# An attention and mixing block on 8 cores: part copies shared with ScalarE, maxima placed by products, doubled steps later, the query's values turned

## The chip, the cores and the metric

The kernel runs on all 8 cores of one Trainium2 chip. Every core runs the same program on its own share: one sequence of the four, and half of its query positions, so that no core waits for another. The metric is the device time in microseconds of the slowest core.

## What is computed

The input is `x` of shape (4, 1024, 128). Two blocks with residual follow on each other, cut here to what matters:

```python
def attn(x, W_qkv, W_out):                    # 16 heads of 8 features
    qkv = einsum('bsd,ndh->bnsh', x, W_qkv)
    q, k, v = split(qkv, 3, axis=-1)
    a = softmax(einsum('bnqh,bnkh->bnqk', q, k) * 8 ** -0.5 + causal_mask)
    out = einsum('bnqk,bnkh->bnqh', a, v)
    out = out.reshape(B, -1, S)               # 128 rows of 1024: head and query mixed
    return einsum('bds,nhd->bsd', out, W_out)

def ffn(x, W_r, W_k, W_v, mu_r, mu_k):        # x_prev is x shifted by one position
    xr = mu_r * x + (1 - mu_r) * x_prev
    xk = mu_k * x + (1 - mu_k) * x_prev
    return sigmoid(xr @ W_r.T) * (square(relu(xk @ W_k.T)) @ W_v.T)

x = x + attn(layernorm(x), W_qkv, W_out)
x = x + ffn(layernorm(x), W_r, W_k, W_v, mu_r, mu_k)
```

The shift by one position means that a core needs one position more than its own: the result of the attention block for the query just before its first. The texts call it the single query, or the query before.

## The kernel before

**Split numbers.** Queries and keys are float32, and the products that score them run in bfloat16. Each number is therefore split into three bfloat16 parts (`hi`, `mid`, `lo`), and all nine products of parts are stacked as 72 rows (`PRODUCT_ROWS`) of the tensors `qa` and `ka`, with 8 mask rows behind them. From row 96 (`MAX_ROW`) `qa` holds three more rows, the parts of the negative maximum of each query's scores; in `ka` the rows opposite are ones. One product of 128 rows thus gives score minus maximum.

**Filling `qa` and `ka`.** Heads 0 and 1 are placed by selection products on TensorE (`place`, tile `sels`) and copied from PSUM by ScalarE and VectorE (`copy_placed`). The other 14 heads are filled by DMAs from `q_parts` and `k_parts` into every ninth row: for each batch of heads (`BATCHES`: 2 to 9, then 10 to 15) two mask loads and 18 part copies, (side, part n, place m), all issued by SyncE's queue. The first chunk of pair 1 waits for the whole of the first batch (semaphore `qk_in[0]`).

**Two passes.** Heads are worked in 8 pairs. The first pass takes 9 chunks of 512 scores a pair, query by row, and VectorE reduces each to maxima (`reduce_chunk`); after the ninth, `whole_max` gives the pair's maximum, and GpSimd splits it in three (`split_max`, four instructions). TensorE turns it into rows (`transpose_max`), ScalarE copies them (`copy_max`), and two DMAs put them into `qa` (`place_max`), from SyncE's queue, or from ScalarE's for pair 1. For pair 0 it is done without a DMA: 16 small products place the rows, 8 into PSUM tile `shared` and 8 into `acc`, from where ScalarE copies one head's and VectorE the other's. The second pass takes 9 chunks (steps) a pair: TensorE multiplies, ScalarE exponentiates (`probs`), GpSimd masks the diagonal. Every few steps a set of TensorE products adds probabilities times values into `acc` (`values(u, k)`); one unit `u` is four heads, and `OUT` turns its result.

**Order.** There is no scheduler: each engine runs its own queue in program order, and semaphores join them. `FILL` gives TensorE's order ahead of step 0, with `AHEAD` first-pass chunks in it. Then each step n has second-pass chunk n, the first-pass chunks of `FP_AT[n]` (two in the steps of `WIDENED_AT`, else one), and the events: `MAXp`, `OUTu`, a set, or a part of the work for the single query (`BEFORE`). First and second pass have three PSUM banks each.

**The single query.** `do_before` on TensorE and `work_on_before` on VectorE compute it beside the rest: scores of all heads in two halves (`scores 0`, `scores 1`), their maximum and bias on VectorE, two exponentials on ScalarE (`b_probs`), transposes in two steps with a ScalarE copy each (`b_probsT`), then `values`, eight float32 products, from which VectorE picks each head's own. Late in the kernel follow a product that gives value and sum as columns (`column`), and mean and variance of the feature column (`mean`, `variance`), each one small product.

## Time and profile before

| | |
|---|---|
| time of the kernel, median of 3 runs | 114.26 us (114.13 to 114.94) |
| time of the profiled execution | 114.12 us |
| its span, first to last instruction, slowest core | 111.9 us |
| spans of the 8 cores | 111.5 to 111.9 us |
| TensorE busy | 97.9 us, 87% of the span |
| VectorE, ScalarE, GpSimd busy | 74.1, 56.9, 52.5 us |
| mean granted TensorE clock | 0.995 to 1.000 on every core |

The profile is one execution on the slowest core. What runs around the span, 2.2 us, belongs to the time. In its rows PE is TensorE's products, PEld its weight loads, DVE VectorE, ACT ScalarE, POOL GpSimd, and SPq and ACTq the issuing of DMAs by SyncE and ScalarE. A busy share says little by itself here, since all engines share each stage: the chain of waits tells which of them the end depends on.

### The profile page before, as it was taken

To read this page: it belongs to the slowest core of one execution; us is meant where nothing else is said; L and a number is where in the kernel's file an instruction comes from. 1 tells how busy PE (TensorE), PEld (TensorE's weight loads), DVE (VectorE), ACT (ScalarE), POOL (GpSimd) and SP (SyncE) were. 2 spreads that over 40 slices of the span, in tenths; PEclk is the share of its full clock that TensorE was granted. 3 is DMA by queue.
4 is the path that set the end of the run, shared out by engine and by line. 5 is a ranking of instruction groups with operands and counts; after the bars stand their busy time and mean duration, and the time that the engine had idled before them with its cause. 6 is when DMAs were issued, how large, how long until landed. Compare 5 with 4: busy or idle time off the path is not lost.

```text
span 111.9 us, 3026 instructions; the slowest of 8 cores (111.5 to 111.9 us)
## 1 busy us (share of the span) xinstructions
PE 97.9 (87%) x1167; PEld 61.6 (55%) x1167; DVE 74.1 (66%) x180; ACT 56.9 (51%) x112; POOL 52.5 (47%) x154
## 2 busy tenths in 40 slices
PE   4998996897688997999977999978999989799960
PEld 4997552273145753555645545635654734599750
DVE  5974697995799869888795788795720300372650
ACT  4013652513336656666774666593566986201530
POOL 6689189924002525635752355674583464114000
PEclk9999999999999999999999999999999999999999
DMA  2892424444343322000000000000000000000002
GB/s 89 211 221 94 70 73 152 122 153 137 61 104 101 123 87 66 7 1 0 8 3 1 7 0 0 2 6 2 0 6 0 2 6 0 0 6 0 3 0 94
DMA packets 4599, 5.65 MB, mean 50 GB/s; under 512 B 1154, under 2 KB 2930, under 8 KB 4586
## 3 DMA queue, kind: packets, MB, share of 16 engines
q1 hardware_dynamic: 4532, 5.46, 18.1%
q8 instruction: 9, 0.15, 0.6%
q14 instruction: 4, 0.03, 0.1%
q10 hardware_dynamic: 54, 0.01, 0.0%
HBM read 2.07 MB, written 0.26 MB: 21 GB/s over the span
## 4 chain that ended last, share of the span: by engine, by line
PE 66%; DVE 15%; ACT 8%; issue 6%; POOL 2%; DVEq 0%; ACTq 0%; POOLq 0%
PE acc L1028 16%; PE scores L1059 13%; PE scores L926 9%; PE shared L863 7%; DVE part_max L724 7%; PE scores L863 5%; PE shared L1037 4%; ACT probs L618 3%; DVE rest L693 2%; PE acc L984 2%; PE scores L903 1%; ACT oT L609 1%; PE scores L934 1%; PE acc L977 1%; DVE k_parts L695 1%
## 5 line engine op out<-in xcount | busy, mean ns | idle before, releaser
L618 ACT ACTIVATE probs<-scores 128x512 f32<-128x512 f32 x72 | 39.6, 600 | 21.5 <-PE scores L1059 21.4
L724 DVE TENSOR_REDUCE part_max<-scores 128x1 f32<-128x512 f32 (+1 forms) x72 | 45.2, 683 | 7.2 <-PE scores L934 4.5
L514 POOL TENSOR_SCALAR_AFFINE_SELECT probs<-probs 128x128 f32<-128x128 f32 (+1 forms) x72 | 19.8, 281 | 33.0 <-ACT probs L618 32.8
L926 PE MATMUL scores<-ka,qa 128*64 128x512 bf16 (+3 forms) x192 | 26.9, 329 | 3.6 <-DVE part_max L724 2.1
L1059 PE MATMUL scores<-qa,ka 128*64 128x512 bf16 (+7 forms) x256 | 27.2, 291 | 0.0
L1028 PE MATMUL acc<-probs,va 128*32 128x512 f32 (+7 forms) x256 | 19.4, 413 | 0.4 <-ACT probs L618 0.4
L1059 PEld LDWEIGHTS scores<-qa,ka 128*64 128x64 bf16 x256 | 11.1, 109 | 9.3 <-ACT probs L618 5.6
L926 PEld LDWEIGHTS scores<-ka,qa 128*64 128x64 bf16 x192 | 10.0, 109 | 10.9 <-DVE part_max L724 6.1
L1028 PEld LDWEIGHTS acc<-probs,va 128*32 128x32 f32 x256 | 6.6, 108 | 8.7 <-issue 5.0
L863 PE MATMUL shared<-ident 128*128 128x128 f32 x44 | 7.6, 356 | 1.6 <-POOL ident L424 1.6
L934 PE MATMUL scores<-later_own,ident_b 128*64 128x128 bf16 (+1 forms) x80 | 8.8, 208 | 0.0
L863 PEld LDWEIGHTS shared<-ident 128*128 128x128 f32 x44 | 7.4, 269 | 1.6 <-POOL ident L424 1.6
L1037 PE MATMUL shared<-out_sel,oT 128*64 128x20 f32 x128 | 4.5, 213 | 2.0 <-ACT max_rows L548 1.2
L432 POOL TENSOR_TENSOR rstd<-var_eps,minus_half 128x4 f32<-128x4 f32 x3 | 3.0, 1017 | 6.2 <-DVE var_eps L663 6.2
L1037 PEld LDWEIGHTS shared<-out_sel,oT 128*64 128x64 f32 x128 | 4.1, 138 | 3.2 <-ACT max_rows L548 1.8
L863 PE MATMUL scores<-ident 128*128 128x128 f32 x48 | 5.9, 279 | 0.0
L863 PEld LDWEIGHTS scores<-ident 128*128 128x128 f32 x48 | 5.5, 192 | 0.1
L441 POOL MEMSET ka<- 64x3072 f32 x2 | 5.3, 2652 | 0.1
L934 PEld LDWEIGHTS scores<-later_own,ident_b 128*64 128x64 bf16 x80 | 4.9, 110 | 0.4
L747 DVE RECIPROCAL inv<-shared 128x32 f32<-128x32 f32 x4 | 1.4, 358 | 5.2 <-PE shared L1037 5.2
L813 DVE SCALAR_TENSOR_TENSOR x1T<-b_cols,cst 128x1 f32<-128x1 f32 x1 | 0.2, 222 | 6.1 <-POOL b_cols L538 6.1
L561 ACT ACTIVATE xn<-x,shift,rstd 128x128 f32<-128x128 f32 x2 | 1.0, 496 | 5.8 <-DVE shift L667 5.8
(146 smaller groups left out, 118.9 us busy)
## 6 DMA issues: line engine op xcount, KB each, us to landing
ka<-k_parts SPq DMA_DIRECT2D x9, 128.0 KB
ka<-k_parts SPq DMA_DIRECT2D x9, 96.0 KB
qa<-q_parts SPq DMA_DIRECT2D x9, 64.0 KB
x<-x_keys SPq DMA_DIRECT2D x2, 256.0 KB, 3.3
qa<-q_parts SPq DMA_DIRECT2D x9, 48.0 KB
wr<-w_rest SPq DMA_DIRECT2D x1, 256.0 KB
x<-x_own SPq DMA_DIRECT2D x1, 256.0 KB, 4.0
out_x<-y SPq DMA_DIRECT2D x2, 128.0 KB, 2.0
```

Source lines behind the costliest of these rows:

```text
L432: g.tensor_tensor(rstd[:, cols], var_eps[:, cols], minus_half[:, cols], ALU.pow).then_inc(rstd_ready, 1)
L441: g.memset(rows[64:128, first:end, :].bitcast(F32), fill).then_inc(cleared_by_pool, 1)
L514: g.affine_select(out=cols, in_=cols, compare_op=ALU.is_ge, fill=0.0, base=OWN, pattern=[[0, len(places)], [1, P]], channel_multiplier=-1) ...
L618: s.activation(probs[:, n % PSLOTS, :], banks_of_second[BANK_OF[n]][:, :], ACT.Exp, scale=SCALE).then_inc(exp_done, 1)
L693: v.tensor_tensor(rest[:, n, :], bank[:, :], dst[:, 0, cols], ALU.subtract).then_inc(rest_done, 1)
L724: v.reduce_max(dst, src, AX.X).then_inc(s1_read, 1)
L863: mm(bank[:, 0:128], ident[:, :], ident[:, :], start=True, stop=True)
L926: last = mm(bank[P * e:P * e + P, at:at + n], qa[:, 2 * p + e, P * j:P * j + P], ka[:, 2 * p + e, k0:k0 + n], start=at == 0, stop=not ends)
L934: last = mm(places[P * e:P * e + P, :, :], ident_b[:, 0:P], later_own[:, :].unsqueeze(1).broadcast_to([128, len(ends), P]), start=False, s ...
L1028: last = mm(acc[VW * h:VW * h + VW, q0:q0 + count], va[:, GH * u + h, i, :], probs[:, n % PSLOTS, at:at + count], start=k == 0, stop=k == ...
L1037: last = mm(shared[P * e:P * e + P, at:at + GH * OUT_COLS], oT[:, j, :], out_sel[:, u, e, j, :, :].rearrange("p n c -> p (n c)"), start=Tr ...
L1059: last = mm(banks_of_second[BANK_OF[n]][P * e:P * e + P, at:at + count], ka[:, h, k0:k0 + P], qa[:, h, q0:q0 + count], start=True, stop=True)
```

## The change

- ScalarE issues five of the first batch's 18 part copies: all three of the keys' middle part, two of the three of their low part. SyncE's queue no longer waits for the first maximum's copy ahead of the second batch.
- The maxima of pairs 0 and 1 are both placed by 16 small products (`place_max_directly`), all into `shared`, at rows 96 and 64, and both copies are made by ScalarE. Pair 1's event is at step 7, where it was at step 4, and its two DMAs are gone.
- `AHEAD` is 12, where it was 14, and seven later steps bring two first-pass chunks (2, 5, 9 to 13) instead of five early ones (0, 2, 4, 6, 8). From step 13 on both orders are the same.
- In `FILL`, both halves of the single query's scores come before the second value projection; the first of them before chunk 8.
- The single query's values are turned: `b_probsT` is the stationary operand, `b_values` the moving one, the result 128 x 32. VectorE picks and sums them in two instructions, and the product `column` is gone; its vector work is done at step 55. The transposes come one step later, `mean` and `variance` two steps earlier.

```diff
-AHEAD = 14
-WIDENED_AT = range(0, 10, 2)
+AHEAD = 12
+WIDENED_AT = 2, 5, 9, 10, 11, 12, 13
+MAX_DIRECT = 2
+DIRECT_AT = 7
+COPIED_BY_ACT = (1, 1, 0), (1, 1, 1), (1, 1, 2), (1, 2, 1), (1, 2, 2)
...
-        + [("first", f) for f in range(4, CHUNKS)] + ["values", ("before", 0), "max", ("before", 1)]
-        + [("first", f) for f in range(CHUNKS, AHEAD)])
+        + [("first", f) for f in range(4, 8)] + [("before", 0), ("first", 8), ("before", 1), "values", ("first", 9), "max"]
+        + [("first", f) for f in range(10, AHEAD)])
...
-BEFORE = {0: "transpose 0", 2: "transpose 1", 5: "values", LATE: "column", LATE + 4: "mean", LATE + 8: "variance"}
+BEFORE = {1: "transpose 0", 3: "transpose 1", 5: "values", LATE + 2: "mean", LATE + 6: "variance"}
...
+        def copy_part(eng, r, side, n, m):
+
+            first, end = BATCHES[r]
+            at = PARTS * m + n if side else PARTS * n + m
+            eng.dma_start((qa, ka)[side][at:PRODUCT_ROWS:PARTS * PARTS, first:end, :],
+                          (q_parts, k_parts)[side][H * first:H * end, n, :]).then_inc(qk_in[r], 16)
...
             for r, (first, end) in enumerate(BATCHES):
                 sp.wait_ge(cleared_by_pool, 2 * (r + 1))
-                if r:
-                    sp.wait_ge(shared_read, reads("MAX0"))
...
             def copy_max(p):
-                if p >= 3:
+                if p < MAX_DIRECT:
+                    for e, row in enumerate(DIRECT_ROWS):
+                        evacuate_shared(f"MAX{p}", qa[MAX_ROW:MAX_ROW + PARTS, 2 * p + e, :],
+                                        shared[row:row + PARTS, :]).then_inc((direct_placed, shared_read)[e], 1)
+                    return
...
             for b in range(len(placed)):
                 if b not in by_dve:
                     copy_placed(b)
+                if b == 2:
+                    act.wait_ge(cleared_by_pool, 2)
+                    act.wait_ge(mid_ready, 3)
+                    for m in range(PARTS):
+                        copy_part(act, 0, 1, 1, m)
+            act.wait_ge(last_lo_ready, 1)
+            for m in range(1, PARTS):
+                copy_part(act, 0, 1, 2, m)
...
                 elif what == "values":
-                    v.tensor_tensor(b_out[:, :], acc[0:VW, 0:128], head_of_sum, ALU.mult).then_inc(b_by_dve, 1)
...
+                    v.tensor_tensor(b_picked[:, :], acc[:, 0:VW], own_head, ALU.mult).then_inc(b_by_dve, 1)
+                    wait_before(dve, "picked")
+                    v.tensor_reduce(b_pair[:, :], b_picked[:, :].rearrange("p (n v) -> p v n", v=2), AX.X,
+                                    ALU.add).then_inc(b_by_dve, 1)
...
+            def place_max_directly(p):
+
+                wait_shared(pe, f"MAX{p}")
+                pe.wait_ge(max_split, p + 1)
                 for j in range(T):
-                    for e, bank in enumerate((shared, acc)):
...
+                    for e, row in enumerate(DIRECT_ROWS):
+                        last = mm(shared[row:row + PARTS, P * j:P * j + P],
+                                  max_parts[:, p % 2, j:PARTS * T:T], ident_b[:, P * e:P * e + P], start=True, stop=True)
...
-                        last = mm(acc[0:VW, 0:128], b_values[:, i, :], b_probsT[:, i, :], start=i == 0, stop=i == T - 1)
+                        last = mm(acc[:, 0:VW], b_probsT[:, i, :], b_values[:, i, :], start=i == 0, stop=i == T - 1)
                     return last
-                if what == "column":
-                    wait_before(pe, "out")
-                    pe.wait_ge(s1_read, STEPS)
-                    return mm(bank1[2][:, 0:2], b_out[:, :], value_or_sum, start=True, stop=True)
...
                 if n % CHUNKS == 0:
                     p = n // CHUNKS
-                    if p == 0:
-                        pe.wait_ge(shared_read, reads("MAX0"))
-                        pe.wait_ge(first_max_placed, 1)
+                    if p < MAX_DIRECT:
+                        pe.wait_ge(direct_placed, p + 1)
                     else:
                         pe.wait_ge(max_in[p % 2], max_copies(p))
+                elif n // CHUNKS < MAX_DIRECT and n % CHUNKS == 1:
+                    pe.wait_ge(shared_read, reads(f"MAX{n // CHUNKS}"))
```

TensorE's queue at the end of `FILL`, before: `scores1_n` are the first pass's banks, `scores2_n` the second's, which also take the single query's scores (from `q_blocks` and `masks_before`).

```order
L926 MATMUL scores1_2<-ka,qa 64x384 x2
L926 MATMUL scores1_2<-ka,qa 64x128 x2
L934 MATMUL scores1_2<-later_own,ident_b 64x2x64 x2
L888 MATMUL acc<-w,xT 128x128 x4
L966 MATMUL scores2_1<-k_whole,q_blocks 128x512
L967 MATMUL scores2_1<-masks_before 128x512
L952 MATMUL shared<-ident_b,max_parts 3x64
L952 MATMUL acc<-ident_b,max_parts 3x64
...
L966 MATMUL scores2_2<-k_whole,q_blocks 128x512
L967 MATMUL scores2_2<-masks_before 128x512
L926 MATMUL scores1_0<-ka,qa 64x512 x2
```

The same place now, up to step 0's product:

```order
L991 MATMUL scores2_1<-k_whole,q_blocks 128x512
L992 MATMUL scores2_1<-masks_before 128x512
L952 MATMUL scores1_2<-ka,qa 64x384 x2
L952 MATMUL scores1_2<-ka,qa 64x128 x2
L960 MATMUL scores1_2<-later_own,ident_b 64x2x64 x2
L991 MATMUL scores2_2<-k_whole,q_blocks 128x512
L992 MATMUL scores2_2<-masks_before 128x512
L914 MATMUL acc<-w,xT 128x128 x4
L952 MATMUL scores1_0<-ka,qa 64x512 x2
L977 MATMUL shared<-ident_b,max_parts 3x64 x16
L952 MATMUL scores1_1<-ka,qa 64x512 x2
L1082 MATMUL scores2_0<-qa,ka 64x512 x2
```

Chunk 8 stands behind the first half of the query's scores, the value projection and the first maximum behind the second half, and two first-pass chunks between the maximum and step 0, where there were five.

ScalarE's queue from the placed heads to the first exponentials, before:

```order
L580 ACTIVATE qa<-scores_2 72x512
L580 ACTIVATE ka<-scores_1 72x512
L580 ACTIVATE ka<-scores_2 72x512
L591 ACTIVATE w_sum_col<-shared 128x1
L592 ACTIVATE w_sum<-shared 128x128
L584 ACTIVATE va<-acc 128x4x16x8 x2
L548 ACTIVATE qa<-shared 3x512
L600 ACTIVATE b_probs<-scores_1,b_bias 128x512
L600 ACTIVATE b_probs<-scores_2,b_bias 128x512
L618 ACTIVATE probs<-scores_0 128x512
```

And now:

```order
L596 ACTIVATE qa<-scores_2 72x512
L383 DMA ka<-k_parts 8x8x1024 x3
L596 ACTIVATE ka<-scores_1 72x512
L596 ACTIVATE ka<-scores_2 72x512
L383 DMA ka<-k_parts 8x8x1024 x2
L615 ACTIVATE w_sum_col<-shared 128x1
L616 ACTIVATE w_sum<-shared 128x128
L600 ACTIVATE va<-acc 128x4x16x8 x2
L561 ACTIVATE qa<-shared 3x512 x2
L623 ACTIVATE b_probs<-scores_1,b_bias 128x512
L623 ACTIVATE b_probs<-scores_2,b_bias 128x512
L641 ACTIVATE probs<-scores_0 128x512
```

Three DMAs stand ahead of the last two placed copies, two behind them, and the maximum has two copies.

TensorE's queue around steps 55 to 57, before (`L989` is `column`, `L942` the transpose of pair 7's maximum):

```order
L1059 MATMUL scores2_1<-qa,ka 64x512 x2
L989 MATMUL scores1_2<-cst,b_out 128x2
L1059 MATMUL scores1_0<-qa,ka 64x448 x2
L1059 MATMUL scores1_0<-qa,ka 64x64 x2
L942 MATMUL shared<-ident_b,max_parts 64x128
L1028 MATMUL acc<-probs,va 32x320 x4
```

And now:

```order
L1082 MATMUL scores2_1<-qa,ka 64x512 x2
L1082 MATMUL scores1_0<-qa,ka 64x448 x2
L1082 MATMUL scores1_0<-qa,ka 64x64 x2
L968 MATMUL shared<-ident_b,max_parts 64x128
L1050 MATMUL acc<-probs,va 32x320 x4
L1050 MATMUL acc<-probs,va 32x192 x4
```

The column's product is gone, and nothing takes its place between the two steps.

## Rows read from the trace of the kernel before

**Rows 1.** Busy time by stretch: PE, PEld, DVE, ACT, POOL, clock, DMA share, GB/s

```profile
30.00:45.00 15.00, 12.92 (x146) 7.72 (x148) 13.54 (x29) 9.07 (x18) 4.77 (x21) 1.00 0.34 93
45.00:60.00 15.00, 13.82 (x203) 7.58 (x197) 12.95 (x26) 10.83 (x23) 8.65 (x36) 1.00 0.02 4
```

**Rows 2.** Chain of waits, 19 to 46 us: start, us, what

```profile
28.82 0.70 DVE b_max L764
...
32.80 0.59 PE acc L977 x4
...
37.60 1.86 PE acc L984 x16
...
42.80 0.36 DVE q_max L735 x3
...
45.05 0.22 PE scores L1059 x4
...
45.52 0.55 PE acc L1028
```

**Rows 3.** Timeline of the fill: start, us, engine, line, names, shapes, count, [idle before]

```profile
19.19 5.92 DVE L724 TENSOR_REDUCE part_max<-scores 128x1 f32<-128x512 f32 x9 [0.58 <-POOL va L465]
...
23.38 0.41 PE L926 MATMUL scores<-ka,qa 128*64 128x384 bf16 x4 [0.23 <-DVE part_max L724]
...
23.77 1.16 PE L888 MATMUL acc<-w,xT 128*128 128x128 f32 x8
...
24.77 1.02 PE L966 MATMUL scores<-k_whole,q_blocks 128*128 128x512 f32 x2
...
25.72 0.39 PE L967 MATMUL scores<-masks_before 8*128 8x512 bf16 x1
...
29.80 5.52 DVE L724 TENSOR_REDUCE part_max<-scores 128x1 f32<-128x512 f32 x9
```

**Rows 4.** ScalarE's and SyncE's queues: timeline, and the source view of line 369

```profile
20.10 0.59 ACT L580 ACTIVATE ka<-scores 72x512 bf16<-72x512 f32 x1 [2.43 <-PE scores L903]
...
21.42 0.59 ACT L580 ACTIVATE ka<-scores 72x512 bf16<-72x512 f32 x1 [0.73 <-PE scores L903]
...
24.01 2.10 SPq L407 DMA_DIRECT2D ka<-k_parts  x3
...
28.74 0.84 PE L926 MATMUL scores<-ka,qa 128*64 128x512 bf16 x6
...
L369 ACTq DMA_DIRECT2D qa<-max_rows x2: 734/970/1207, 38.2 to 39.5; - x2
```

**Rows 5.** Timeline of ScalarE: the query's exponentials, steps 0 and 6 to 8

```profile
29.92 1.27 ACT L600 ACTIVATE b_probs<-scores,b_bias 128x512 f32<-128x512 f32 x2 [1.88 <-DVE b_bias L769]
...
31.83 0.60 ACT L618 ACTIVATE probs<-scores 128x512 f32<-128x512 f32 x1 [0.64 <-PE scores L1059]
...
40.24 1.58 ACT L618 ACTIVATE probs<-scores 128x512 f32<-128x512 f32 x3 [2.06 <-PE scores L1059]
```

**Rows 6.** Timeline of weight loads: 128 columns for 1 and 8 moving, 64 for 20

```profile
14.12 0.30 PEld L1000 LDWEIGHTS shared<-ones,wr 128*128 128x128 f32 x2
...
14.35 0.30 PEld L1001 LDWEIGHTS shared<-xT,w 128*128 128x128 f32 x2
...
59.96 1.01 PEld L1037 LDWEIGHTS shared<-out_sel,oT 128*64 128x64 f32 x32 [0.89 <-ACT max_rows L548]
```

**Rows 7.** Timeline of VectorE behind the query's values

```profile
40.09 1.29 DVE L724 TENSOR_REDUCE part_max<-scores 128x1 f32<-128x512 f32 x2 [1.39 <-PE scores L934]
...
41.30 0.27 DVE L771 TENSOR_TENSOR b_out<-acc,cst 32x128 f32<-32x128 f32 x1
```

**Rows 8.** Timeline at steps 55 and 56

```profile
83.00 0.38 PE L989 MATMUL scores<-cst,b_out 32*128 32x2 f32 x2
...
83.28 0.20 POOL L504 TENSOR_TENSOR max_parts<-max_rest,max_parts 128x8 bf16<-128x8 f32 x1
...
83.62 0.22 PE L942 MATMUL shared<-ident_b,max_parts 128*64 128x128 bf16 x1
```

More of the change, by code:

```diff
@@ L42 @@
 MAX_ROW = 96
+DIRECT_ROWS = 96, 64
 VW = 32
@@ L103 @@
 OUT_COLS = 5
+OWN_HEAD, HAS_BEFORE, LATER, PICKS = 128, 128 + VW, 128 + VW + 1, 128 + VW + 1 + P
+CONSTS = PICKS + 2 * GH * OUT_COLS
 WEIGH_AT = 10, 21, 44, 50
@@ L325, in build @@
         by_dve = (1, 3)
-        before_by_dve = ("max 0", "max 1", "max", "bias", "out", "over the sum", "features", "x1", "less its mean",
+        before_by_dve = ("max 0", "max 1", "max", "bias", "picked", "out", "over the sum", "features", "x1", "less its mean",
                          "squares", "variance")
@@ L360, in max_copies @@
         def max_copies(p):
-            return 32 * (p // 2 + p % 2)
+            return 32 * (p // 2)
         def place_max(eng, p):
@@ L399, in _ @@
                     for side in range(2):
+                        if r == 0 and all((side, n, m) in COPIED_BY_ACT for m in range(PARTS)):
+                            continue
                         if r == 0 and n < 2:
@@ L404, in _ @@
                         for m in range(PARTS):
-                            at = PARTS * m + n if side else PARTS * n + m
-                            src = (q_parts, k_parts)[side]
-                            sp.dma_start((qa, ka)[side][at:PRODUCT_ROWS:PARTS * PARTS, first:end, :],
-                                         src[H * first:H * end, n, :]).then_inc(qk_in[r], 16)
-            for p in range(MAX_BY_SYNC, PAIRS):
+                            if r or (side, n, m) not in COPIED_BY_ACT:
+                                copy_part(sp, r, side, n, m)
+            for p in range(MAX_DIRECT, PAIRS):
                 place_max(sp, p)
@@ L627, in _ @@
                     read_acc(ACC_AT[n])
-                name = EVENTS.get(n - 1, "")
-                if name.startswith("MAX"):
+                name = EVENTS.get(n if n == DIRECT_AT else n - 1, "")
+                if name.startswith("MAX") and (name != "MAX1" or n == DIRECT_AT):
                     copy_max(int(name[3]))
@@ L757, in column, with column_of_before @@
                 return b_cols[:, k:k + 1]
+            def column_of_before():
+                wait_before(dve, "out")
+                v.reciprocal(column(0), b_pair[:, 1:2]).then_inc(b_by_dve, 1)
+                wait_before(dve, "over the sum")
+                dve.wait_ge(w_sum_ready, 1)
+                v.scalar_tensor_tensor(column(1), b_pair[:, 0:1], column(0), w_sum_col[:, :], ALU.mult,
+                                       ALU.mult).then_inc(b_by_dve, 1)
+                wait_before(dve, "features")
+                v.tensor_tensor(column(2), column(1), before_col[:, :], ALU.add).then_inc(b_by_dve, 1)
             def work_on_before(what):
@@ L809, in _ @@
                     work_on_before(name)
+                if n == LATE:
+                    column_of_before()
             dve.wait_ge(b_rstd_ready, 1)
@@ L1022, in values @@
                 elif k == 0:
-                    wait_before(pe, "out")
+                    wait_before(pe, "picked")
                 for piece in range(1 if k in (0, SETS - 1) else 2):
@@ L1065, in events @@
                 name = EVENTS.get(n, "")
-                if name.startswith("MAX"):
+                if name == "MAX1":
+                    place_max_directly(1)
+                elif name.startswith("MAX"):
                     transpose_max(int(name[3]))
@@ L1163 @@
     before_rows = np.zeros((T, 128 + S), bf16)
-    consts = np.zeros((128, 2 * 128 + 3 + P + 2 * GH * OUT_COLS), np.float32)
+    consts = np.zeros((128, CONSTS), np.float32)
     for n in range(N):
```

56 lines of the change are left out of this document (18 added, 38 removed).

## The prediction

> **What bounds the kernel now.** I read the busy times by stretch first [rows 1]. From 30 to 45 us VectorE is busy 13.5 of 15 us and TensorE 12.9; from 45 to 60 us TensorE has 13.8 of 15. The chain of waits [rows 2] says the same in order: maxima on VectorE, the single query's values on TensorE for 1.86 us, maxima again, and at 45.5 us the first set of probabilities times values. Behind it TensorE hands work to itself until the tail. So whatever brings that first set forward should bring the end forward by as much, and the question for each edit is where that mark goes. I write f0 to f71 for the first-pass chunks, nine a pair, and step n for the n-th second-pass chunk. Both kernels have issued f0 to f32 when the first set starts: 14 ahead and 19 in steps 0 to 13, now 12 ahead and 21 in the same steps. VectorE's sum up to there is the same, so only its start and its idle time can move the mark.
>
> **The fill: f8, the query's scores, the values.** VectorE reduces f0 to f8 without a gap, 19.19 to 25.11 us, 0.66 each [rows 3]. f8 was issued at 23.38; now the first half of the query's scores goes ahead of it. That half runs from 24.77 to 26.11 [rows 3], with its first weight load ahead 1.45 us, and can start behind f7, at about 23.0, so it is done by 24.5; f8 then ends at 24.85, where VectorE is free at 24.45. It loses 0.4. In return the second half runs from 24.65 to 26.1, where its maximum was started at 28.82 [rows 2]. VectorE: f8 to 25.5, the pair's maximum (0.36, rows 2) to 25.9, both score maxima (0.7 each) to 27.15, bias to 27.5. The last part is as before: 28.82 for the second maximum, 29.80 for f9 [rows 2, 3]. So f9 is reduced from 27.5 instead of 29.8: **2.25 us earlier**. TensorE by then: second value projection 26.1 to 27.2 (1.16, rows 3), f9 to 27.5, 16 placing products to 27.95, f10, f11.
>
> **Part copies.** SP's last three issues end at 26.11, 0.70 each [rows 4]. f9 started at 28.74 [rows 4], right behind the query's scores, so the copies had landed at most 2.6 us behind their last issue; for an f9 at 27.1 that would be no proof. Five issues go to ScalarE. Its only own ones took 0.73 and 1.21 us [rows 4]. Three fall in its 2.43 us of idle time before 20.10 [rows 4], from 17.7: 2.1 to 3.6 us. I take one at 1.2 and two at 0.73, 2.7, which is 0.3 too long and is swallowed because the next copy comes only at 21.42. Two more run 22.0 to 24.0 at most, and the value copy behind them ends by 24.9, wanted at 26. SP is done with the batch at about 22.6, ScalarE by 24.0, and with the 2.6 the data are there by 26.6: 0.5 us of room for f9, or more. The second batch starts 5 us earlier on SP; its rows are wanted at f45, so it costs nothing.
>
> First the row: with SP issuing copies for most of 30 to 45 us the DMA engines are busy for a share of 0.34 [rows 1], so two issuers find free engines. In "DMA: Bandwidth & Descriptors" (Issuing engines are not separate DMA queues) the Trainium skill says that issuing from several engines saves only sequencer time, as all share the same 16 DMA engines. By that the transfers could pile up; at 0.34 there is room for twice the traffic, and the sum stays; (E) below is the other way.
>
> **ScalarE takes over as the clock of the first steps.** It now makes both placing copies (0.59 each, as its other copies of 512 columns, rows 4; VectorE made one). One after another: second value copy 27.2 to 27.8, wait for the products, copies 28.0 to 29.1, the query's two exponentials 0.64 each (1.27 for two, rows 5) to 30.35, step 0's exponential at **30.35** against 31.83: 1.5 earlier, not 2.25. Step 1's products need the first of the query's exponentials, as before, and start at 29.9. On TensorE I count 0.22 for a chunk of either pass, 0.28 with its masks, and 0.6 for a four-block transpose [rows 2]; ScalarE has 0.50 to 0.55 between starts of back-to-back exponentials (three in 1.58, rows 5). Now steps 0, 1, 3, 4, 6, 7, 8 bring one chunk each, 2 and 5 two. VectorE, at 0.61 a chunk (nine in 5.52, rows 3), is then fed at: f12 29.4, f13 30.6, f14 31.65, f15 31.95, f16 32.5, f17 34.0 (behind the second transpose, which waits for ScalarE's copy at 32.6), f18 34.3, f19 34.7. It goes idle 0.4 before f13, 0.45 before f14, 0.5 before f17, 0.25 in smaller pieces: **1.6 us** lost, where before it lost nothing from 29.8 to 38.7, where the 1.39 ahead of 40.09 begin [rows 7].
>
> **The turned values.** They start at 35.05 (second transposed copy ends 34.9). Before: eight products of 128 moving columns, 16 float32 passes at 0.115, 1.86 us. Now the 128 columns are the weights and 32 columns move. With one and with eight moving columns behind 128x128 float32 weights the second load starts 0.11 behind the first (two loads of 0.19 span 0.30), and from the first load of the one group to the first of the next are 0.23 (14.12 to 14.35), again two passes [rows 6]. So 16 x 0.115 = 1.84: **nothing saved**. Bounds: 0.5 us if the pace were that of 64 weight columns (32 loads in 1.01, rows 6), 3.0 at 0.19 a pass (two in 0.38, rows 8). I take 1.85, since those two groups have these weights and even fewer moving columns.
>
> In "TensorE: Matmul & The Clock Gate" (LDWEIGHTS) the Trainium skill times a weight load by its columns, not its rows; 128 columns come to 0.107 there, and the turned form would cost 16 x 0.107 = 1.7, also no gain. The same page (The mechanism) says that a load overlaps running products only in another row group; by that a pass would cost its product on top, 0.03 for 32 columns, and the turned form 16 x 0.137 = 2.2, 0.3 more than the sum has. In rows 6 a pass with eight moving columns takes no more than one with a single column, so I leave it out.
>
> VectorE finishes f19 at 36.25 and gets f20 at 37.55: 1.3 idle, as 1.39 before [rows 7]. Taking out the picked values is now two instructions; the one took 0.27 [rows 7], I count 0.45 for the two with the wait between, 0.2 more.
>
> **The second direct placing.** Pair 1's sixteen products are issued at 37.8 (its maximum is read by 35.1, and POOL's four instructions, 0.20 each as in rows 8, take 1.1 with their gaps, so it isn't late), cost TensorE 0.6 instead of 0.22, and ScalarE copies twice after step 7's exponential, 38.45 to 39.55. Step 9 needs the first, so it starts at 39.2; step 10 the second. f22 was issued ahead of step 9 and f23 lands at 39.85, exactly when VectorE has finished f22. No idle here, but no cover either: each 0.1 that ScalarE is later costs 0.1. What goes: two DMAs of ScalarE beside idle time.
>
> **The mark.** VectorE takes f21 from 38.6 without gaps through the doubled steps 9 to 13: f26 done 42.4, maximum to 42.7, f29 at 44.55. f32 is issued when f29 is read, 44.67, and the first set starts at 45.0 against 45.5. By the other account: 2.25 - 1.6 (fed too slowly) + 0.1 (1.39 to 1.3) - 0.2 (picking) = 0.55. **Gain 0.5.** Pair 2's maximum passes TensorE at 44.0, one step later than before and five steps ahead of its use, which takes over 4 us.
>
> **Late.** One product for the column goes, 0.31 us at 83.0 [rows 8]. But pair 7's maximum comes next, and POOL's last split instruction ended at 83.48, 0.14 before it was issued at 83.62 [rows 8]. Without the column TensorE waits there for POOL: 0. The mean two steps earlier puts 0.3 ahead of step 58's products, the variance 0.3 ahead of a wait for the output copy; between -0.2 and +0.2, I take 0.
>
> **Sum.** The profiled execution took 114.12 us with a span of 111.9, 2.2 around it; the median is 0.14 above. 111.9 - 0.5 = 111.4, with 2.2 113.6, on the median **113.7**.
>
> **Rivals.** (A) Turned values at the price of narrow weights: 0.5 instead of 1.85, and the 1.3 of idle time is gone: 112.4. For it: four times fewer moving columns. Against: rows 6. Chance 0.12. (B) The first steps don't starve VectorE; the 1.6 isn't lost: 112.1. Against: ScalarE's row of instructions from 27.2 has no gap. Chance 0.10. (C) ScalarE's issues all cost 1.2, 3.6 for three: the placed copies end 0.5 late, f5 and all behind it by 0.5: 114.2. For it: 1.21 is one of two samples. Chance 0.17. (D) Slower: the chain products - exponential - copy - transpose decides steps 0 to 6 alone. Before, step 0's exponential was at 31.83 and step 6's at 40.24 [rows 5], 8.4 us; I count 7.0, since VectorE held TensorE up there. If the round trip held it up, the 8.4 stay: 113.7 + 1.4 = 115.1. It turns into a loss when these steps take over 7.5 us. Against: between 30 and 39 us VectorE had no gap. Chance 0.09. (E) The copies land after 27.1 all the same, because the second batch shares the engines: f9 at about 28, 114.2. Chance 0.05.
>
> **Numbers.** Forecast 0.47, within 0.5 of 113.7 by the unknown copies and issue times. The range reaches past A below and most of the way to D above: 112.3 to 114.9, leaving out B in part and D. A measurement of this kernel tells about 1% from no change (113.1 and 115.4). Faster by more: A, B and 0.05 of the forecast, 0.27; slower by more: the far half of D, 0.05; the rest 0.68.
>
> **What the changed profile would show.** f9's reduction at 27.5, step 0's exponential at 30.3, values in 1.8 to 1.9 us, TensorE's first set at 45.0, and from there all rows 0.5 earlier. Wrong would be: values under 1 us (A), VectorE without gaps from 27.5 to 35 (B), the ScalarE copy at 20.1 moved past 21 (C), over 7.5 us from step 0's exponential to step 6's (D).

## The result and the profile after

| | before | after |
|---|---|---|
| median of 14 runs each | 114.31 us | 116.15 us |
| ratio to before, 95% interval | | 1.0086 [1.0048, 1.0124] |
| time of the profiled execution | 114.12 us | 115.15 us |
| its span, slowest core | 111.9 us | 113.3 us |
| spans of the 8 cores | 111.5 to 111.9 us | 111.9 to 113.3 us |

The changed kernel is slower, where 0.5 us of gain was forecast. The ratio leaves out executions in which a whole die ran at a lower clock, as happens with either kernel, and those over 1.5% above the kernel's fastest (three of after); the medians contain them, and "undisturbed" below means an execution without such a die.

The spread over the cores is the first thing to see: 0.4 us before, 1.4 us now. Something that differs from core to core has come onto the path. The chain of waits of the slowest core, core 7, names it (start, us, what):

```profile
22.68 0.67 SPq L383
23.36 0.04 issue
23.40 5.50 DMA ka<-k_parts
28.91 0.14 issue
29.04 0.41 PE scores L952 x2
29.45 0.35 PE shared L977 x16
29.82 0.59 ACT qa L561
...
36.97 1.94 PE acc L1009 x16
...
46.89 0.99 PE acc L1050 x8
```

Before, this stretch of the chain was maxima on VectorE [rows 2]. Now it runs through SyncE's issues and one part copy, which lands 5.5 us after its issue began, and then through f9 (`PE scores L952`). The timeline of both queues and of f9 on the same core:

```profile
15.71 2.10 SPq L383 DMA_DIRECT2D ka<-k_parts  x3
...
17.45 2.92 ACTq L383 DMA_DIRECT2D ka<-k_parts  x3
17.85 5.50 SPq L383 DMA_DIRECT2D qa<-q_parts  x6
...
21.73 1.40 ACTq L383 DMA_DIRECT2D ka<-k_parts  x2
...
23.40 1.30 SPq L383 DMA_DIRECT2D ka<-k_parts  x1
...
24.74 1.14 SPq L400 DMA_DIRECT2D ka<-key_rows  x1
...
29.04 0.41 PE L952 MATMUL scores<-ka,qa 128*64 128x512 bf16 x2 [1.36 <-DMA ka<-k_parts]
```

Three issues of SyncE took 2.10 us as long as it was alone, 0.70 each as in [rows 4]. The six that ran beside ScalarE's took 5.50, or 0.92 each, and the last one 1.30, though ScalarE's last had ended at 23.13. SyncE was done with the batch at 24.70, where 22.6 was forecast, and began the second batch at once. The bracket in the last row is TensorE's wait: 1.36 us for the first batch. f9 waited on every core, 0.30, 1.34, 0.34, 1.05, 1.08, 0.62, 0.52 and 1.36 us on cores 0 to 7.

VectorE on core 7, behind that:

```profile
29.48 2.56 DVE L747 TENSOR_REDUCE part_max<-scores 128x1 f32<-128x512 f32 x4 [1.58 <-PE scores L952]
32.57 0.69 DVE L747 TENSOR_REDUCE part_max<-scores 128x1 f32<-128x512 f32 x1 [0.53 <-PE scores L960]
33.75 1.89 DVE L747 TENSOR_REDUCE part_max<-scores 128x1 f32<-128x512 f32 x3 [0.49 <-PE scores L960]
36.01 0.69 DVE L747 TENSOR_REDUCE part_max<-scores 128x8 f32<-128x512 f32 x1 [0.38 <-PE scores L960]
...
39.51 0.69 DVE L747 TENSOR_REDUCE part_max<-scores 128x1 f32<-128x512 f32 x1 [1.23 <-PE scores L952]
40.12 0.18 DVE L804 TENSOR_TENSOR b_picked<-acc,cst 128x32 f32<-128x32 f32 x1
40.33 0.19 DVE L806 TENSOR_REDUCE b_pair<-b_picked 128x2 f32<-128x32 f32 x1
```

f9 is reduced from 29.48, where 27.5 was forecast. The gaps of 0.53, 0.49 and 0.38 us and the one of 1.23 behind the values are those that the prediction counted (0.4, 0.45 and 0.5, and 1.3).

TensorE around steps 55 to 61, where `L968` is the transpose of pair 7's maximum and `L1015` mean and variance, answers to [rows 8]:

```profile
84.99 0.22 PE L968 MATMUL shared<-ident_b,max_parts 128*64 128x128 bf16 x1 [0.33 <-POOL max_parts L517]
...
86.47 0.38 PE L1015 MATMUL scores<-b_cols,ones 128*128 128x1 f32 x2
...
88.47 0.38 PE L1015 MATMUL scores<-b_cols,ones 128*128 128x1 f32 x2
```

Where the column's product was, TensorE now waits 0.33 us for GpSimd's split.

**One clock for all cores.** Every trace counts from its core's own first instruction, and from there the first keys take up to 1.0 us longer on one core than on another. So below I count from the moment when ScalarE starts to write the first keys into `k_parts` (11.3 to 12.3 us). The marks are starts in the timeline, which has the first set 0.07 us earlier than the chain (46.81 for 46.89). Before, the first set stood 33.85 us behind that moment and the last instruction on VectorE 97.3 to 97.4, on all cores alike. After: first set 33.85 to 34.90, last result 97.6 to 98.6. The cores of the short waits lost 0.2 us by the last result, those of the long ones 1.3.

### The profile page after: what moved, and what is told of

The parts are those of the page before. It is cut to its first block, busy times and chain, and to the rows that moved or that the text cites. A ratio compares the mean times of both kernels' runs of the same rounds, so it can differ in the third digit from the quotient of the medians.

```text
span 113.3 us, 3052 instructions; the slowest of 8 cores (111.9 to 113.3 us)
## 1 busy us (share of the span) xinstructions
PE 98.0 (87%) x1180; PEld 61.2 (54%) x1180; DVE 73.8 (65%) x180; ACT 58.4 (52%) x114; POOL 52.6 (46%) x154
## 4 chain that ended last, share of the span: by engine, by line
PE 53%; ACT 12%; DMA 8%; SPq 8%; issue 6%; DVE 5%; POOL 5%; DVEq 0%; ACTq 0%; POOLq 0%
PE acc L1050 14%; PE scores L1082 11%; SPq L383 8%; PE scores L952 7%; ACT probs L641 6%; PE scores L889 5%; DMA ka<-k_parts 5%; PE shared L1059 4%; DMA x<-x_keys 4%; PE acc L1009 2%; ACT qa L561 2%; DVE stats L677 1%; ACT oT L632 1%; PE acc L1002 1%; PE scores L960 1%
## 5 line engine op out<-in xcount | busy, mean ns | idle before, releaser
L747 DVE TENSOR_REDUCE part_max<-scores 128x1 f32<-128x512 f32 (+1 forms) x72 | 45.7, 684 | 10.3 <-PE scores L960 4.8
L527 POOL TENSOR_SCALAR_AFFINE_SELECT probs<-probs 128x128 f32<-128x128 f32 (+1 forms) x72 | 19.9, 281 | 32.7 <-ACT probs L641 32.5
L952 PE MATMUL scores<-ka,qa 128*64 128x512 bf16 (+3 forms) x192 | 27.0, 329 | 3.5 <-DMA ka<-k_parts 1.4
L952 PEld LDWEIGHTS scores<-ka,qa 128*64 128x64 bf16 x192 | 9.8, 109 | 9.6 <-issue 3.6
```

Of the source, the lines that this page charges most:

```text
L527: g.affine_select(out=cols, in_=cols, compare_op=ALU.is_ge, fill=0.0, base=OWN, pattern=[[0, len(places)], [1, P]], channel_multiplier=-1) ...
L747: v.reduce_max(dst, src, AX.X).then_inc(s1_read, 1)
L952: last = mm(bank[P * e:P * e + P, at:at + n], qa[:, 2 * p + e, P * j:P * j + P], ka[:, 2 * p + e, k0:k0 + n], start=at == 0, stop=not ends)
```

## Experiments

In the expectations "the first issue of a part copy of the keys" is the same moment. Here are the marks (first set, last result, both from that moment, on the cores at full clock) and TensorE's waits at f9. `e1_sp_waits` has too few undisturbed executions for a ratio.

| version | f9 waits, us | first set | last result | ratio |
|---|---|---|---|---|
| before | 0 | 33.84 to 33.87 | 97.3 to 97.4 | 1 |
| after | 0.30 to 1.36 | 33.85 to 34.90 | 97.6 to 98.6 | 1.0086 |
| `e1_sp_waits` | 0 to 0.29 | 33.46 to 33.83 | 97.2 to 97.6 | |
| `b1_old_no_wait` | 0.27 to 1.09 | 33.85 to 34.38 | 97.3 to 97.9 | 1.0118 |
| `b2_old_act_copies` | 0 | 33.83 to 33.85 | 97.3 to 97.4 | 0.9985 |
| `e6_wait_late` | 0 to 0.44 | 33.47 to 33.98 | 97.0 to 97.5 | 0.9972 |
| `e7_wait_late_max` | 0 | 33.42 to 33.43 | 96.9 | 0.9938 |
| `e8_wait_late_small` | 0 | 33.46 to 33.48 | 97.0 | 0.9947 |
| `e9_wide_early` | 0 to 0.23 | 32.75 to 33.05 | 96.2 to 96.6 | 0.9916 |
| `e10_all` | 0 | 32.70 to 32.72 | 96.2 | 0.9848 |

### Taking the second batch away from the first

`e1_sp_waits`: SyncE's wait is back.

```diff
                 sp.wait_ge(cleared_by_pool, 2 * (r + 1))
+                if r:
+                    sp.wait_ge(shared_read, reads("MAX0"))
```

> The changed kernel, with one part undone: SyncE's queue waits again for the first maximum's copy before it issues the second batch of loads. In the changed kernel chunk f9 waited 0.3 to 1.4 us for the first batch, on every core. Theory S (the second batch, issued right behind the first, takes DMA engines and issue time from it): the first batch lands 1 us or more earlier, the wait for it is gone or under 0.3 us on all cores, and the ratio to the kernel before falls from 1.009 to 0.998 to 1.001. Rival T (it is the two issuers, or the sheer amount of data, and the second batch has no part in it): f9 waits as long, ratio 1.008 to 1.010.

f9 waited 0, 0.29, 0, 0, 0.17 and 0 us on the six cores at full clock, and the last result came at 97.2 to 97.6. Two undisturbed executions took 114.19 and 114.87 us, two of before beside them 114.01 and 114.22. The loss is gone and hardly anything is gained: 0.1 us at the last result on the cores without a wait, though their first set comes 0.4 earlier (`e6_wait_late` shows where that goes). So the wait that the change removed was what kept the second batch out of the first one's way.

`b1_old_no_wait`: the kernel before without that wait, the same edit the other way round.

> The kernel before, with one edit: SyncE no longer waits ahead of the second batch. Theory S: the second batch's transfers share the engines with the last part copies of the first, which then land 1 to 3 us later than their 28.7 us, so f9, unhindered before, waits 1 to 2.5 us and the time rises by 1 to 2%. Rival (only two issuers at once make the delay): with a single issuer the order of the queue keeps the first batch ahead, f9 waits 0 and the ratio is 1.000.

115.38 us against 114.35, ratio 1.0118 [1.0068, 1.0168], on one issuer. On core 0:

```profile
23.99 2.10 SPq L405 DMA_DIRECT2D ka<-k_parts  x3
26.14 0.47 SPq L385 DMA_DIRECT2D ka<-key_rows  x1
26.66 0.33 SPq L385 DMA_DIRECT2D qa<-query_rows  x1
27.03 2.12 SPq L405 DMA_DIRECT2D qa<-q_parts  x3
...
29.85 0.84 PE L924 MATMUL scores<-ka,qa 128*64 128x512 bf16 x6 [1.09 <-DMA ka<-k_parts]
```

The batch is issued by 26.09 as before [rows 4], yet f9 starts 1.1 us later, at 29.85. The waits were 0.3 to 1.1 us on the eight cores, mostly below the 1 to 2.5 expected. The rival, that a single queue keeps the first batch ahead, falls. The ratio says more than the delay is worth: the last result came at most 0.5 us later than before, and the rest goes with a mean clock of about 0.98 on one to four cores in three of the four executions (more on this at `a_again`).

`b2_old_act_copies`: the kernel before, ScalarE issuing the five part copies, SyncE's wait kept (the diff is that of `copy_part`, `COPIED_BY_ACT` and ScalarE's queue in the change).

> The kernel before, with one edit: ScalarE issues the same five part copies, SyncE keeps its wait ahead of the second batch. Theory S: f9 was not waiting before, so the copies bring nothing here, and ScalarE's five issues lie in its idle time: ratio 0.998 to 1.002. Rival (ScalarE's issues hold up its placed copies, and with them f5 to f8): all behind them 0.3 to 1 us later, ratio 1.003 to 1.009.

113.99 us against 114.35, ratio 0.9985 [0.995, 1.002]: no difference. Its queues on core 0:

```profile
17.45 2.72 ACTq L376 DMA_DIRECT2D ka<-k_parts  x3
17.85 5.54 SPq L376 DMA_DIRECT2D qa<-q_parts  x6
...
21.73 1.40 ACTq L376 DMA_DIRECT2D ka<-k_parts  x2
...
23.43 0.67 SPq L376 DMA_DIRECT2D ka<-k_parts  x1
28.43 0.28 SPq L393 DMA_DIRECT2D ka<-key_rows  x1
...
29.02 0.84 PE L942 MATMUL scores<-ka,qa 128*64 128x512 bf16 x6
```

Here the second batch starts only at 28.43, and six of SyncE's issues still take 5.54 us. So two effects are apart now. With two issuers SyncE's issues are stretched; that costs room. The second batch delays the landing; that is most of what f9 waits for.

`e2_sp_alone`: the changed kernel, all 18 copies on SyncE, second batch right behind. ScalarE's lines that issued its five are out as well.

```diff
-COPIED_BY_ACT = (1, 1, 0), (1, 1, 1), (1, 1, 2), (1, 2, 1), (1, 2, 2)
+COPIED_BY_ACT = ()
```

> The changed kernel, with all 18 part copies of the first batch issued by SyncE again and none by ScalarE; the second batch still follows without a wait. SyncE's last part copy should be issued by 26.4 us. Theory S (the second batch's traffic delays the landing): the landing is 4 to 5 us behind that, f9 starts at 30 to 31, and the ratio rises to 1.015 to 1.025. Rival T (two issuers slow each other, so that the second one gains nothing): the landing is 2 to 2.6 us behind the last issue as before the change, f9 starts at 28.5 to 29.0, and the ratio is 1.005 to 1.010, as with five copies on ScalarE.

The one undisturbed execution took 118.66 us, against 114.01 and 114.22: 4%, twice what was expected. The waits at f9, 2.3 to 3.8 us, explain a part: f9 began 1.1 to 2.4 us later than before (28.74), at 29.8 to 31.1. Counted from the common moment it is 18.1 to 19.5 us, where `b1_old_no_wait`, also with one issuer, had 17.4 to 18.3. One thing that differs is a single long issue: on each core of `e2_sp_alone` one of the part copies took SyncE 1.06 to 1.98 us, with no other engine issuing. Why, I can't say. The rest is TensorE's clock; core 5 (busy times of PE, PEld, DVE, ACT, POOL, then clock, DMA share, GB/s):

```profile
26.00:30.00 4.00, 1.61 (x10) 1.06 (x9) 1.77 (x7) 0.60 (x1) 1.39 (x5) 1.00 0.44 133
30.00:34.00 4.00, 3.12 (x28) 1.19 (x30) 2.31 (x4) 2.13 (x4) 0.00 (x0) 0.50 0.43 116
34.00:38.00 4.00, 3.91 (x35) 2.17 (x35) 1.98 (x4) 2.64 (x6) 0.77 (x3) 0.65 0.33 103
38.00:42.00 4.00, 3.65 (x39) 2.84 (x39) 3.19 (x8) 1.80 (x4) 1.61 (x7) 1.00 0.35 108
```

TensorE was busy for 1.61 of the 4 us from 26 to 30; from 30 to 34 the granted clock was 0.50, the lower of its two levels (1.2 instead of 2.4 GHz). A four-block transpose took 1.12 us there, at 34.92, and 0.63 at 37.88. `a_again` shows the same in the changed kernel itself.

`a_again`: the changed kernel once more.

> The changed kernel once more, for the spread of its landing times. Theory S (two issuers and the second batch behind them delay the first batch's last copies): f9 waits 0.3 to 1.4 us for the first batch again, on every core, the first set stands 33.9 to 34.9 us behind the first issue of a part copy of the keys, and the end 97.7 to 98.7 behind it. If the waits in the profiled execution were a chance of that one execution (rival), at least half of the cores wait under 0.2.

f9 waited 0.5, 0.4, 1.7, 1.3, 1.2, 1.6, 1.9 and 0.9 us, so the first profile was no chance. The four executions took 114.99, 117.30, 117.56 and 117.61 us. On cores 2 and 5 the mean clock of the execution was 0.97 and the span 115.8 and 115.6 us, where the others had 112.1 to 113.6. Core 2:

```profile
26.00:30.00 4.00, 2.26 (x30) 1.59 (x31) 1.98 (x7) 0.62 (x2) 1.38 (x5) 1.00 0.49 128
30.00:34.00 4.00, 3.29 (x18) 1.29 (x16) 2.89 (x5) 3.39 (x6) 0.48 (x2) 0.61 0.34 109
34.00:38.00 4.00, 4.00 (x35) 2.39 (x36) 1.98 (x3) 1.68 (x3) 0.59 (x2) 0.54 0.34 102
38.00:42.00 4.00, 3.65 (x46) 2.90 (x42) 2.29 (x7) 1.85 (x4) 1.31 (x6) 1.00 0.20 64
```

Its first set came 37.6 us behind the common moment, where a core with about the same wait at full clock (core 6, 1.9 us) had 35.4: the fall of the clock cost about 2 us. It doesn't follow each long wait, and core 6 had been busy even less, 2.09 of the 4 us. Over all executions it shows as a second group of cores with a mean clock between 0.96 and 0.99:

| kernel | cores at 0.99 or more, median span | cores at 0.96 to 0.99, median span |
|---|---|---|
| after, 14 executions, less six cores of disturbed ones | 82, 112.7 us | 24, 114.45 us |
| before, 23 executions beside `a_again` | 172, 111.8 us | 12, 114.1 us |
| `e6` to `e10`, 40 executions | 320, 110.6 to 111.7 us | 0 |

The kernel before, in whose profile f9 waits for no copy, shows it too, on 12 of 184 cores against 24 of 106 in after. So it is more frequent with the waits, but they may not be its only occasion; no trace shows a core of before with the lower clock. The time is that of the slowest core, so one such core sets it. Of the eleven undisturbed executions of after, the four in which every core kept its clock took 114.95 to 115.39 us, the profiled one among them, and the seven in which one or more did not 115.26 to 117.97.

`e5_small_batch`: a first batch with fewer heads in the changed kernel.

```diff
-BATCHES = ((2, 10), (10, 16))
+BATCHES = ((2, 8), (8, 16))
```

> The changed kernel with the first batch cut from 8 heads to 6 (heads 2 to 7, then 8 to 15): as many DMAs, each of the first batch with three quarters of the bytes, those of the second with a third more. If the landing is set by the bytes in the way, the first batch lands 1 us or more earlier, f9 waits less than 0.3 us and the ratio is 0.998 to 1.002. If it is set by the time that issuing takes, which does not hang on the size, f9 waits as long as now and the ratio stays at 1.007 to 1.010.

f9 waited 0, 1.12, 0.20, 0.30, 0, 0.43, 0 and 0 us; the last result came at 97.2 to 97.7 on seven cores and at 98.4 on the one with 1.12. Its two undisturbed executions took 113.92 and 115.12 us. SyncE's six issues took 4.4 to 4.9 us instead of 5.3 to 5.9. Fewer bytes help the issues and the landing alike, though they don't free every core.

`e3_max_first`: the first maximum's sixteen products ahead of f9.

```diff
-..., ("before", 1), "values", ("first", 9), "max"]
+..., ("before", 1), "values", "max", ("first", 9)]
```

> The changed kernel with one pair of entries of the fill exchanged: the first maximum is placed before f9, not behind it. The wait for the first batch stays, but the placing copies, the query's exponentials and step 0 no longer stand behind it. If the loss is that ScalarE's row of work starts behind the landing (its exponential of step 0 at 32.2 on the slowest core), that exponential comes 0.8 to 1.3 us earlier and the ratio falls from 1.009 to 1.000 to 1.004. If it is VectorE that counts, which gets f9 only with the landing either way, the ratio stays at 1.007 to 1.010.

Not as expected: on the six cores with 0.98 or more of the clock f9 waited 1.6 to 2.3 us, longer than in after, and the only undisturbed execution took 115.53 us. f9 began 17.7 to 18.4 us behind the common moment, against 16.1 to 17.1 in after and 16.1 to 17.7 in `a_again`, so the spread seen so far doesn't cover it; whether the order or chance did it stays open. `e7_wait_late_max` below tries the same order where the landing is no question.

### What the rest of the change is worth

`e6_wait_late`: SyncE's wait back, and mean and variance two steps later, as before.

```diff
+                if r:
+                    sp.wait_ge(shared_read, reads("MAX0"))
...
-BEFORE = {1: "transpose 0", 3: "transpose 1", 5: "values", LATE + 2: "mean", LATE + 6: "variance"}
+BEFORE = {1: "transpose 0", 3: "transpose 1", 5: "values", LATE + 4: "mean", LATE + 8: "variance"}
```

> The changed kernel with SyncE's wait for the first maximum's copy put back ahead of the second batch, and with mean and variance two steps later, where they were before. If the second batch and those two places are all that costs time, f9 hardly waits, first set 33.5 to 33.6 us behind the first issue of a part copy of the keys, end 97.0 to 97.1 behind it (before 33.8 and 97.3): ratio to the kernel before 0.996 to 0.999, the likely best version. Rival: the two late products were not the cause of the 0.2 us lost behind the first set; then the end stays at 97.3 and the ratio at 1.000.

113.84 us against 114.35, ratio 0.9972 [0.994, 1.0004], an interval that still holds 1. f9 waited on three cores (0.20 to 0.44 us); on two more it began 0.1 and 0.2 us later than on the other three. Core 3 is one of these three; rows of SyncE, TensorE, VectorE and ScalarE:

```profile
17.20 6.01 SPq L383 DMA_DIRECT2D qa<-q_parts  x6
...
23.26 1.19 SPq L383 DMA_DIRECT2D ka<-k_parts  x1
...
26.95 0.41 PE L954 MATMUL scores<-ka,qa 128*64 128x512 bf16 x2
...
27.40 2.56 DVE L749 TENSOR_REDUCE part_max<-scores 128x1 f32<-128x512 f32 x4
...
29.03 0.28 SPq L400 DMA_DIRECT2D ka<-key_rows  x1
...
30.12 1.08 ACT L643 ACTIVATE probs<-scores 128x512 f32<-128x512 f32 x2
...
34.89 1.94 PE L1011 MATMUL acc<-b_values,b_probsT 128*128 128x32 f32 x16 [0.35 <-ACT b_probsT L649]
...
44.74 1.06 PE L1052 MATMUL acc<-probs,va 128*32 128x512 f32 x8
```

Up to the first set this is the kernel as the prediction took it to run. From the common moment (11.26 us here, 11.60 in the profile before) f9's reduction, step 0's exponential, the values and the first set stand at 16.1, 18.9, 23.6 and 33.5 us; forecast were 15.9, 18.75, 23.45 and 33.4. From the first set to `OUT2`'s first product it takes 42.14 us (86.88 less 44.74), before 42.17 (87.62 less 45.45), after 42.57 (89.38 less 46.81). So mean and variance two steps earlier cost 0.4 us at `OUT2`. At the last result 0.2 of it are left: it stands 63.75 us behind the first set in after and in `e1_sp_waits`, which differs from `e6_wait_late` in these two places alone, and 63.5 in before and in `e6_wait_late`.

`e7_wait_late_max` and `e8_wait_late_small`: `e6_wait_late` with the edit of `e3_max_first`, and with that of `e5_small_batch`.

> The version with SyncE's wait and the later mean and variance, and the first maximum's sixteen products ahead of f9, where they don't wait for the part copies. If the placed maximum's copies are the clock of the first steps, they begin 0.2 to 0.4 us earlier and f9 0.4 later, so VectorE loses 0.4 at f9: first set 33.5 to 33.9 us behind the first issue of a part copy, ratio to the kernel before 0.996 to 1.000. Rival (the earlier run of this order in the unrepaired kernel, where f9 was 1 us later still, was no chance): f9 waits for the batch by over 1 us again, ratio 1.003 to 1.012.

> The version with SyncE's wait and the later mean and variance, and a first batch of heads 2 to 7 instead of 2 to 9, a quarter less bytes. If the batch's own bytes and the two issuers were still what holds f9 on some cores (0.24 to 0.44 us on three of eight), f9 waits nowhere and the end is 0.1 to 0.3 us earlier on these cores: ratio 0.994 to 0.998. Rival: the second batch, now bigger, comes late for f36 or so, some tenths slower than with the old batches.

113.64 us both, against 114.31: ratios 0.9938 [0.992, 0.9957] and 0.9947 [0.9918, 0.9976]. f9 waited on no core in either, first set 33.4 to 33.5, last result 96.9 to 97.0 on all eight. The order of maximum and f9 matters by nothing else: `e7` ends where `e6`'s cores without a wait do. It beat its expectation, since a later f9 costs nothing here: on core 0 VectorE starts it 0.5 us later (16.6 us behind the common moment, 16.1 on `e6`'s core 3), but then has f9 to f13 without the gap of 0.53 ahead of f13. The rival, another wait of over 1 us, falls.

`e9_wide_early`: `e6_wait_late` with the doubled steps elsewhere.

```diff
-WIDENED_AT = 2, 5, 9, 10, 11, 12, 13
+WIDENED_AT = 0, 2, 4, 6, 8, 10, 12
```

> The version with SyncE's wait and the later mean and variance, and the seven doubled steps at 0, 2, 4, ... 12 instead of 2, 5, 9 to 13. If VectorE starves in the first steps because most bring one chunk (the prediction's 1.6 us), its idle time from f12 to f19 shrinks by 0.5 us or more; if ScalarE's chain of exponentials is what sets the steps, as the prediction says, that is given back before the first set, which moves by less than 0.3. Ratio 0.994 to 1.000. Rival: more first-pass products ahead of the transposes and values put these later, and the first set is 0.3 to 1 us later, ratio 1.000 to 1.007.

113.54 us against 114.31, ratio 0.9916 [0.9865, 0.9967]. The first set moved by 0.7 us, more than the 0.3 expected. VectorE on core 0:

```profile
27.40 3.77 DVE L749 TENSOR_REDUCE part_max<-scores 128x1 f32<-128x512 f32 x6
31.69 1.89 DVE L749 TENSOR_REDUCE part_max<-scores 128x8 f32<-128x512 f32 x3 [0.52 <-PE scores L962]
33.61 0.35 DVE L760 TENSOR_REDUCE q_max<-part_max 128x4 f32<-128x36 f32 x3
33.87 1.88 DVE L749 TENSOR_REDUCE part_max<-scores 128x1 f32<-128x512 f32 x3
37.42 1.29 DVE L749 TENSOR_REDUCE part_max<-scores 128x1 f32<-128x512 f32 x2 [1.67 <-PE scores L954]
```

Of three gaps ahead of the values that came to 1.40 us in `e6_wait_late` (0.53, 0.49 and 0.38, as in the profile after) one of 0.52 is left. The gap behind the values grew from 1.23 to 1.67 us. What counts is the restart behind it: in both versions at 37.4 us (37.43 on core 3 of `e6_wait_late`, whose common moment is the same 11.3), but now with twelve chunks done since f9, where it was eleven. Pair 2's maximum starts 0.73 us earlier for it (41.45 against 42.18). ScalarE's exponentials of steps 0 and 2 began at 30.11 and 31.41, against 30.12 and 31.42: more chunks at the same pace of steps, so ScalarE's chain didn't take the gain back.

`e10_all`: all four edits.

> All four edits of the versions with SyncE's wait in one: mean and variance two steps later, first batch of heads 2 to 7, first maximum's products ahead of f9, doubled steps at 0, 2, ... 12. If the gains are where the three single versions showed them (0.8 us of idle time of VectorE in the first steps, 0.1 by the order of maximum and f9, no wait for part copies on any core), the first set stands 32.6 to 32.8 us behind the first issue of a part copy of the keys, the end 96.1 to 96.3 behind it (before 97.3), and the ratio to the kernel before is 0.989 to 0.992. Rival: the edits share one gain (what sets the first steps is ScalarE's chain in all of them), and the end stays at 96.4 to 96.6 as with the doubled steps alone, ratio 0.992 to 0.994.

112.86 us against 114.62, ratio 0.9848 [0.9819, 0.9876], the best version. First set 32.7 us and last result 96.2 on all eight cores, as expected; no f9 waits. By these marks the gain is 1.1 us of 114.6. That the ratio says more comes in part from the kernel before, of whose 88 cores in these executions 8 had the lower mean clock, and none of the 48 of `e10_all`: against the six executions of before without such a core (median 114.37) the gain is 1.5 us.

## Why the prediction was wrong

**What bounds the kernel** was read rightly: the first set's place decides. Where it moved by 1.37 us on the slowest core (46.89 against 45.52), the end moved with it.

**Part copies: this step failed.** The prediction took the data to be there by 26.6 us, left 0.5 us of room for f9, and said of the second batch's earlier start that "it costs nothing". Three things were off in it. SyncE's issues were counted at 0.70 us, since that is what they took alone [rows 4]; beside ScalarE's they took 0.92, and the last one 1.30, and the batch was issued 2.1 us later than forecast, 1.8 of it the stretching and 0.3 the core's later common moment. That used up the room: with the second batch away f9, ready at 26.95 us, began at once on three cores, 0.1 and 0.2 us late on two, and waited 0.20 to 0.44 us on three. The second batch did the rest: with it f9 waited 0.3 to 1.4 us on every core, in another execution up to 1.9. The price was asked for in the wrong place, too. The prediction asked when the second batch's rows are wanted (f45) and not what else was still in flight when it starts. The share of 0.34 on which it leaned was taken from 30 to 45 us; from 16 to 30 us it was 0.41 on core 5 before and 0.46 on core 7 after.

Rival (E) was this mechanism, with 0.05 of the chance and 114.2 us. Its price was too low even by its own time: f9 at 28 instead of 27.1 is 0.9 us, which would be 114.6, since what f9 loses the first set loses too (34.90 us on core 7 of after, with a wait of 1.36, and 33.48 on core 3 of `e6_wait_late`, with none). The wait was up to 1.36 us, on the worst core of eight, and with it came more often a fall of TensorE's clock, which neither the forecast nor a rival had. The rule cited there (the Trainium skill, "DMA: Bandwidth & Descriptors", Issuing engines are not separate DMA queues), that DMAs of all issuers run on the same 16 engines and interleave, agrees with `b1_old_no_wait`, where copies issued later on the same queue held up earlier ones by up to 1.1 us. By it the prediction should have given (E) far more.

**The fill** was right once the wait is taken out: `e6_wait_late` has f9's reduction 0.2 us later than forecast, counted from the common moment, and the first set 0.1 us.

**ScalarE as the clock, VectorE starved:** right. Step 0's to step 6's exponential took 7.1 us in the profile after (32.21 to 39.29), 7.0 forecast, so (D) falls; the gaps came to 1.40 us where 1.6 was counted, so (B) falls. What the prediction left unsaid is that this price could be avoided in part: `e9_wide_early` wins 0.7 us of it back. The expectation there, that ScalarE's chain would take the gain back, was wrong.

**ScalarE's issues:** 2.92 us for three (0.97 each), between the 2.7 taken and the 3.6 of (C). Its placed copy that stood at 20.10 [rows 4] started at 20.42 with a core 0.3 us later, so nothing moved, and (C) falls.

**Turned values:** right. 1.94 us instead of 1.86 [rows 2], where 1.85 was taken and 0.5 was the rival (A). With 128x128 float32 weights a pass took 0.11 us, whether 1, 8 [rows 6], 32 or 128 columns move (the eight passes of a value projection with 128, from 13.12 us in the profile before, are over when the next product starts at 14.01). The 1.86 was another shape, weights of 32 columns and 128 moving ones, and came to 0.11 a pass as well. Two estimates by rules of the Trainium skill stood beside the sum, both from "TensorE: Matmul & The Clock Gate": by the rule that a load overlaps products only in another row group (The mechanism) 2.2 us, and by the weight load's price by columns (LDWEIGHTS) 1.7. The measured 1.94 lies between.

**The second direct placing** had no cover, as forecast: step 9 waited 0.23 us for ScalarE's copies at 41.04 (in `e6_wait_late` the order still reached its forecast mark).

**Late:** the column's place was taken by a wait of 0.33 us for GpSimd: 0, as forecast. Mean and variance, put at 0 between -0.2 and +0.2, cost 0.2 us: the upper bound.

**The sum.** In the profiled execution the first set stood 1.9 us behind the forecast (46.89 against 45.0): 0.3 the core's later common moment, 1.4 the wait, 0.2 the smaller remainder. 0.2 is lost late. The median is another 1.0 us above that execution, by the cores whose clock fell and by three disturbed executions; the forecast's range ended at 114.9.

**Open.** What makes one core wait 0.3 and the other 1.4 us for the same copies, and why the clock falls on some of the cores with long waits and not on others, and on a few of the kernel before; and what stretches a single issue when SyncE issues alone. I didn't undo the turned values or the direct placing alone; their prices are read from rows.

## What to carry to other kernels

A wait that looks like a leftover can be what keeps a later batch of transfers out of the way of one that is wanted soon: before it is removed, ask what is in flight then, not only when the new data are wanted. Put a duration measured with one issuer into a sum with two only with an allowance (here a third), and give a landing that is to be 0.5 us ahead of its use the price of its spread over eight cores. And give an idle TensorE two prices: the wait, and a chance that the clock falls behind it.

## What the runs showed of the hardware

- When ScalarE issued DMAs too, SyncE's issues took longer: 0.70 us each alone, 0.83 to 1.0 beside the other (4.95 to 6.12 us for six), also when no later batch is queued. SyncE alone had single long issues as well (one of 1.06 to 1.98 us on each core of `e2_sp_alone`), but none in before and `b1_old_no_wait`.
- Copies issued behind others on the same queue delay the landing of the earlier ones: on core 0 f9 began at 29.85 us, of which 1.09 was its wait, with the last copy issued by 26.09 as in before, where f9 didn't wait.
- A TensorE that was busy 1.61 or 2.26 of 4 us was granted 0.50 to 0.65 of its clock in the next two stretches of 4 us, at about 2 us of cost in the second case; another core, busy 2.09 of 4 us, kept its clock.
- Counted from each core's own first instruction, the first keys were written 11.3 to 12.3 us in, up to 1.0 us apart in one launch, which adds to every comparison of marks between cores.
